# Low-rank weight pairs multiplied out on the chip ahead of their stage, and a cross-attention's query and output weights folded into its keys and values

**Trace summary.** How to read it: one execution, slowest core, us unless ns; L and a number is a source line. 1 busy time by engine, 2 the same in 40 slices (tenths; PEclk the granted TensorE clock), 3 DMA queues, 4 the chain that set the end, 5 groups by cost and what they waited for, 6 DMA issues and landing times.

```text
span 280.7 us, 5474 instructions; the slowest of 8 cores (273.9 to 280.7 us)
## 1 busy us (share of the span) xinstructions
PE 254.2 (91%) x1998; PEld 182.8 (65%) x1998; DVE 181.1 (65%) x651; ACT 145.8 (52%) x419; POOL 35.7 (13%) x74
## 2 busy tenths in 40 slices
PE   8859989999999997999998888989899998988996
PEld 3337647799999954656454435558677765457894
DVE  1325597657886679853645697935676046578996
ACT  2542568587888614967642256563565534423231
POOL 2022320100000400000112210011233010110000
PEclk9986999999999999999999999999999999999999
DMA  7559999300000037000000000000000000000000
GB/s 166 68 200 345 338 298 370 153 0 2 0 5 0 2 112 337 2 2 2 0 2 0 0 2 0 1 2 1 2 0 2 0 4 0 1 0 2 0 4 19
DMA packets 4353, 17.16 MB, mean 61 GB/s; under 512 B 1123, under 2 KB 2019, under 8 KB 3558
## 3 DMA queue, kind: packets, MB, share of 16 engines
q1 hardware_dynamic: 4326, 16.81, 18.3%
HBM read 16.67 MB, written 0.13 MB: 60 GB/s over the span
## 4 chain that ended last, share of the span: by engine, by line
PE 48%; DVE 32%; ACT 6%; issue 5%; DMA 4%; POOL 2%; SPq 2%; POOLq 0%; DVEq 0%; ACTq 0%
PE ps L949 6%; PE ps L922 5%; PE ps L950 5%; DVE smx L598 5%; PE ps L418 5%; DMA idx_i<-in_idx 4%; DVE p L602 4%; PE ps L509 3%; POOL rstd L401 2%; DVE xn L405 2%; DVE val L1058 2%; DVE st L393 2%; PE ps L525 2%; PE ps L531 2%; PE ps L429 2%
## 5 line engine op out<-in xcount | busy, mean ns | idle before, releaser
L418 PE MATMUL ps<-zeros_bf 128*128 128x512 bf16 x154 | 48.7, 390 | 0.0
L401 POOL TENSOR_TENSOR rstd<-ve,neghalf 128x1 f32<-128x1 f32 x36 | 19.9, 553 | 177.1 <-DVE ve L397 177.0
L949 PE MATMUL ps<-xnT,w_all 128*128 128x128 f32 x192 | 38.3, 281 | 0.4 <-DVE hT L1061 0.3
L950 PE MATMUL ps<-xnT,w_all 128*128 128x128 f32 x192 | 37.1, 275 | 0.0
L922 PE MATMUL ps<-w_all,hT 128*128 128x128 f32 x192 | 31.8, 280 | 2.3 <-DVE hT L1061 1.3
L949 PEld LDWEIGHTS ps<-xnT,w_all 128*128 128x128 f32 x192 | 29.2, 192 | 1.9 <-DVE hT L1061 1.0
L950 PEld LDWEIGHTS ps<-xnT,w_all 128*128 128x128 f32 x192 | 29.2, 192 | 0.0
L922 PEld LDWEIGHTS ps<-w_all,hT 128*128 128x128 f32 x192 | 26.0, 191 | 3.9 <-DVE acc L1102 2.2
L989 ACT ACTIVATE sg<-ps,gate_half 128x128 f32<-128x128 f32 x64 | 24.0, 375 | 8.5 <-PE ps L950 5.7
L1055 DVE SCALAR_TENSOR_TENSOR hT<-sg,val 128x128 f32<-128x128 f32 x64 | 17.3, 293 | 11.3 <-ACT val L990 11.0
L990 ACT ACTIVATE val<-ps,cols 128x128 f32<-128x128 f32 x64 | 24.0, 376 | 0.0
(11 more groups left out here) (293 smaller groups left out, 459.7 us busy)
## 6 DMA issues: line engine op xcount, KB each, us to landing
w_all<-in_w SPq DMA_DIRECT2D x4, 1536.0 KB, 22.0
w_all<-in_w SPq DMA_DIRECT2D x1, 3076.0 KB, 10.8
w_all<-in_w SPq DMA_DIRECT2D x1, 2048.0 KB, 31.6
w_all<-in_w SPq DMA_DIRECT2D x5, 256.0 KB, 21.6
w_all<-in_w SPq DMA_DIRECT2D x1, 768.0 KB, 26.7
w_all<-in_w SPq DMA_DIRECT2D x1, 512.0 KB, 6.1
w_all<-in_w SPq DMA_DIRECT2D x1, 400.0 KB, 25.5
wt<-in_qw SPq DMA_DIRECT2D x1, 384.0 KB, 22.3
```

Source lines behind the costliest of these rows:

```text
L401: nc.gpsimd.tensor_tensor(z.rstd, z.ve, neghalf[:, :], ALU.pow).then_inc(z.sem["rstd"], 1)
L418: nc.tensor.matmul(z.bank[bank][:, a:512], zeros_bf[:, 0:128], zeros_bf[:, a:512], start=True, stop=True)
L949: nc.tensor.matmul(gate_ps, m.weights(j, "gate"), z.xnT, start=True, stop=True)
L950: nc.tensor.matmul(value_ps, m.weights(j, "value"), z.xnT, start=True, stop=True).then_inc(z.sem["f_psum"], 1)
```

**Timings so far.**

| | before |
|---|---|
| device time, three runs | 278.13, 279.93, 280.53 us (median 279.93) |
| profiled execution | 282.59 us, span of the slowest core (core 2) 280.7 us |
| spans of cores 0 to 7 | 274.7, 275.6, 280.7, 274.9, 273.9, 276.3, 274.2, 275.9 us |
| granted TensorE clock | 1.0 on every core but core 2, with 0.988 (0.90 from 14 to 21 us, 0.61 from 21 to 28 us) |
| busy share of core 2 | PE 91%, PEld 65%, DVE 65%, ACT 52%, POOL 13% |
| fillers (line 418) | 154, 48.7 us busy, mean 390 ns |
| core 2, 222 to 248 us | PE 24.07, DVE 13.57, ACT 11.76, POOL 3.28 us busy of 26.00 |
| core 2, 133 to 165 us | PE 28.86, DVE 19.93, ACT 12.84, POOL 5.80 us busy of 32.00 |

**Task.**

```python
def _L2_ffn_ref(x, U1, V1, b1, U2, V2, b2):           # D_MODEL, D_FF, RANK = 128, 512, 32
    P = jnp.einsum('bsd,dr->bsr', x, U1)
    H = jax.nn.gelu(jnp.einsum('bsr,rf->bsf', P, V1) + b1)
    Q = jnp.einsum('bsf,fr->bsr', H, U2)
    return jnp.einsum('bsr,rd->bsd', Q, V2) + b2

def _L3_xattn_ref(k, v, q, Wk, Wv, bv, Wq, bq, Wo, bo):   # k = v = context (77 rows), one head
    kp = jnp.einsum('bsd,ed->bse', k, Wk)
    vp = jnp.einsum('bsd,ed->bse', v, Wv) + bv
    qp = jnp.einsum('bsd,ed->bse', q, Wq) + bq
    scores = jnp.einsum('bqd,bkd->bqk', qp, kp) / jnp.sqrt(128)
    probs = jax.nn.softmax(scores, axis=-1)
    ctx = jnp.einsum('bqk,bkd->bqd', probs, vp)
    return jnp.einsum('bqd,ed->bqe', ctx, Wo) + bo
...
    x = x + _L1_ffn_ref(_layernorm(x), ...)      # six quantised linear layers in a row, 128 x 128
    x = x + _L2_attn_ref(_layernorm(x), ...)
    x = x + _L2_xattn_ref(_layernorm(x), ctx_1024, ...)
    x = x + _L2_ffn_ref(_layernorm(x), ...)
    x = x + _L3_attn_ref(_layernorm(x), ...)
    x = x + _L3_xattn_ref(ctx_1024, ctx_1024, _layernorm(x), ...)
    x = x + _L3_ffn_ref(_layernorm(x), ...)      # eight experts
```

**Modification.** In the low-rank feed-forward the pairs U1 V1 (128 x 512) and U2 V2 (512 x 128) are multiplied out on the chip at the start of the second layer's feed-forward, U1 V1 by stream 0 and U2 V2 by stream 1, and copied into the place of the first block's weights (`low1`, `low2`). The block itself then takes four products in and four out. In the last cross-attention the query weights are multiplied with the keys and the output weights with the values, per stream; the query bias comes in by a product of its own, the output bias with the values, and the division by the sum of the exponentials is done with the residual. `TURNS` and `HUMS` are new throughout; the strings have 154 fillers before (84 and 70) and 136 after (73 and 63).

```diff
@@ -58,7 +58,7 @@
     ("L1_ffn", [("L1f_la", 768), ("L1f_lb", 768)]),
     ("L2_attn", [("L2a_wq", 128), ("L2a_wk", 128), ("L2a_wv", 128), ("L2a_wo", 128)]),
     ("L2_xattn", [("L2x_wkv", 2048), ("L2x_wq", 1024), ("L2x_wo", 1024)]),
-    ("L2_ffn", [("L2f_u1", 32), ("L2f_v1", 512), ("L2f_u2", 128), ("L2f_v2", 128)]),
+    ("L2_ffn", [("L2f_wide", 512), ("L2f_narrow", 128)]),
     ("L3_attn", [("L3a_wqkv", 384), ("L3a_wo", 128)]),
     ("L3_xattn", [("L3x_wq", 128), ("L3x_wk", 128), ("L3x_wv", 128), ("L3x_wo", 128)]),
     ("L3_ffn", [("L3f_wg", E3), ("L3f_x", E3 * X3)]),
...
@@ -170,33 +172,33 @@
 
 
 
-TURNS = [[0, 3, 1, 2, 8, 6, 1, 7, 1, 4, 1, 4, 6, 1, 1, 1, 7, 3, 1, 2, 1, 2, 1, 2, 1, 4, 6, 4, 1, 2, 1, 4, 2, 1, 2, 4, 11,
...
-HUMS = ['000000001000101010000010100101011101000001000001000000001100101011110001101101000001011010001000101101100000000100100010111000010011000111111111110000000000001000100000000000000110000111000000111110001000000100010010101110001010001111010',
...
+TURNS = [[0, 3, 4, 1, 2, 1, 3, 3, 2, 3, 4, 13, 1, 1, 10, 2, 2, 3, 1, 10, 1, 3, 6, 2, 2, 11, 15, 1, 3, 7, 1, 6, 1, 2, 1,
...
+HUMS = ['0000011010110100101000111001110110010000000001000000000001000000011000000000000000001010000100000010000000001100111100100101110100100111111101111100000000000001010000000000000100010010000001111010010010000100001000000000001110011110101',
...
 HUM_START = 20
...
@@ -288,6 +294,9 @@
         wide = w_all[:, free_at:free_at + NB * (8 * SC + HX * DX)]
         assert free_at + NB * (8 * SC + HX * DX) <= WSPAN["L0_ffn"][1]
 
+        low1 = w_all[:, LOW_AT:LOW_AT + 512]
+        low2 = w_all[:, LOW_AT + 512:LOW_AT + 1024]
+
         class Stream:
 
 
...
@@ -432,10 +441,10 @@
             act.wait_ge(*at("xnT_psum", k))
             nc.scalar.copy(dst, z.bank[bank][:, 0:128]).then_inc(z.sem["xnT_ready"], 1)
 
-        def bias_pe(dst, name, a=0):
+        def bias_pe(dst, name, a=0, n=128):
 
             at, _ = RAT[name]
-            nc.tensor.matmul(dst, ones_bf[:, :], rows_bf[:, at + a:at + a + D], start=True, stop=False)
+            nc.tensor.matmul(dst, ones_bf[:, 0:n], rows_bf[:, at + a:at + a + D], start=True, stop=False)
 
         def residual_dve(dve, at, z, src):
             dve.wait_ge(*at("y_psum", 1))
...
@@ -1143,11 +1152,32 @@
             bias_pe(y, "L1f_bias", i * 128)
             nc.tensor.matmul(y, lhs, un(wt, i), start=False, stop=True).then_inc(z.sem["y_psum"], 1)
 
+        def low_rank_pe(pe, at, z):
+
+            for other in streams:
+                pe.wait_ge(*other.at("L1_attn")("x_done", 1))
+            if z.i == 0:
+                nc.tensor.matmul(z.bank[1][:, :], w("L2f_narrow")[0:RANK, :], w("L2f_wide")[0:RANK, :], start=True,
+                                 stop=True).then_inc(low_psum[z.i], 1)
+            else:
+                for b in range(4):
+                    ins = nc.tensor.matmul(z.bank[1][:, b * D:(b + 1) * D], w128("L2f_wide", b)[RANK:2 * RANK, :],
+                                           w("L2f_narrow")[RANK:2 * RANK, :],
+                                           start=True, stop=True)
+                ins.then_inc(low_psum[z.i], 1)
+
+        def low_rank_act(act, at, z):
+
+            act.wait_ge(low_psum[z.i], 1)
+            nc.scalar.copy(low1 if z.i == 0 else low2, z.bank[1][:, :]).then_inc(low_set[z.i], 1)
+
         def l1_ffn_pe(pe, at, z):
-            yield
-            yield from hums(z, 1, 5)
+            low_rank_pe(pe, at, z)
+            yield
+            yield from hums(z, 0, 5)
             flip_pe(pe, at, z, z.xn)
             yield
+            pe.wait_ge(low_set[z.i], 1)
             for blk in range(3):
                 yield from hums(z, 1, 2)
                 l1_linear_pe(pe, at, z, z.xnT, 2 * blk, 2 * blk + 1)
...
@@ -1164,6 +1194,7 @@
                     yield
 
         def l1_ffn_act(act, at, z):
+            low_rank_act(act, at, z)
             yield
             flip_act(act, at, z, z.xnT)
             yield
...
@@ -1530,54 +1561,39 @@
             flip_pe(pe, at, z, z.xn)
             yield
             yield from hums(z, 3, 2)
+            for made in low_set:
+                pe.wait_ge(made, 1)
             pe.wait_ge(*at("xnT_ready", 1))
-            nc.tensor.matmul(z.bank[3][0:RANK, 0:S], w("L2f_u1"), z.xnT, start=True, stop=True).then_inc(z.sem["q_psum"], 1)
-            yield
-            pe.wait_ge(*at("q_ready", 1))
             for b in range(4):
-                ins = nc.tensor.matmul(z.bank[b // 2][:, (b % 2) * S:(b % 2 + 1) * S], w128("L2f_v1", b)[0:RANK, :],
-                                       z.qT[0:RANK, :], start=True, stop=True)
+                ins = nc.tensor.matmul(z.bank[b // 2][:, (b % 2) * S:(b % 2 + 1) * S], un(low1, b), z.xnT, start=True, stop=True)
                 if b % 2:
                     ins.then_inc(z.sem["f_psum"], 1)
             yield
+            yield from hums(z, 3, 2)
+            y = z.bank[2][:, 0:D]
+            bias_pe(y, "L2f_b2")
             for b in range(4):
-                yield
-                yield from hums(z, 2, 1)
                 pe.wait_ge(*at("f_ready", b + 1))
-                ins = nc.tensor.matmul(z.bank[3][0:RANK, 0:S], w("L2f_u2", b * RANK, b * RANK + RANK), un(z.f, b),
-                                       start=(b == 0), stop=(b == 3))
-            ins.then_inc(z.sem["o_psum"], 1)
-            yield
-            yield from hums(z, 1, 2)
-            pe.wait_ge(*at("oT_ready", 1))
-            bias_pe(z.bank[2][:, 0:D], "L2f_b2")
-            nc.tensor.matmul(z.bank[2][:, 0:D], z.oT[0:RANK, :], w("L2f_v2")[0:RANK, :], start=False,
-                             stop=True).then_inc(z.sem["y_psum"], 1)
-            yield
+                ins = nc.tensor.matmul(y, un(z.f, b), un(low2, b), start=False, stop=(b == 3))
+                if b == 3:
+                    ins.then_inc(z.sem["y_psum"], 1)
+                yield
+                yield from hums(z, 3, 1)
 
         def l2_ffn_act(act, at, z):
             yield
             flip_act(act, at, z, z.xnT)
-            yield
-            act.wait_ge(*at("q_psum", 1))
-            nc.scalar.copy(z.qT[0:RANK, :], z.bank[3][0:RANK, 0:S]).then_inc(z.sem["q_ready"], 1)
             yield
             for b in range(4):
                 act.wait_ge(*at("f_psum", b // 2 + 1))
                 nc.scalar.activation(un(z.f, b), z.bank[b // 2][:, (b % 2) * S:(b % 2 + 1) * S], ACT.Gelu_apprx_tanh,
                                      bias=col("L2f_b1", b)).then_inc(z.sem["f_ready"], 1)
                 yield
-            act.wait_ge(*at("o_psum", 1))
-            nc.scalar.copy(z.oT[0:RANK, :], z.bank[3][0:RANK, 0:S]).then_inc(z.sem["oT_ready"], 1)
-            yield
 
         def l2_ffn_dve(dve, at, z):
             x_stats_dve(dve, at, z)
             yield
             normed_dve(dve, at, z, z.x, z.xn)
-            yield
-            yield
-            yield
             yield
             residual_dve(dve, at, z, z.bank[2][:, 0:D])
             yield
...
@@ -1676,51 +1692,56 @@
 
 
         def l3_xattn_pe(pe, at, z):
-            kT, v, pT = z.kT[:, 0:SC], z.xm[0:SC, :], z.f[0:SC, 0:S]
+            kT, vT, qk, vw = z.kT[:, 0:SC], z.qT[:, 0:SC], z.oT[:, 0:SC], z.xm[0:SC, :]
 
             pe.wait_ge(*at("x_done", 0))
-            nc.tensor.matmul(z.bank[0][:, 0:SC], w("L3x_wk"), z.ctxT, start=True, stop=True).then_inc(z.sem["k_psum"], 1)
-            nc.tensor.matmul(z.bank[1][0:SC, 0:D], z.ctxT, w("L3x_wv"), start=True, stop=True).then_inc(z.sem["v_psum"], 1)
-            yield
-            yield from hums(z, 3, 4)
+            nc.tensor.matmul(z.bank[0][:, 0:SC], w("L3x_wk"), z.ctxT, start=True, stop=True).then_inc(z.sem["c_psum"], 1)
+            nc.tensor.matmul(z.bank[1][:, 0:SC], w("L3x_wv"), z.ctxT, start=True, stop=True).then_inc(z.sem["c_psum"], 1)
+            yield
+            yield from hums(z, 3, 1)
+            pe.wait_ge(*at("c_ready", 1))
+            nc.tensor.matmul(z.bank[0][:, 0:SC], w("L3x_wq"), kT, start=True, stop=True).then_inc(z.sem["c_psum"], 1)
+            yield
+            yield from hums(z, 3, 1)
+            pe.wait_ge(*at("c_ready", 2))
+            bias_pe(z.bank[1][0:SC, 0:D], "L3x_bo", n=SC)
+            nc.tensor.matmul(z.bank[1][0:SC, 0:D], vT, w("L3x_wo"), start=False, stop=True).then_inc(z.sem["c_psum"], 1)
+            yield
+            yield from hums(z, 3, 3)
             flip_pe(pe, at, z, z.xn)
+            yield
+            pe.wait_ge(*at("c_ready", 3))
+            nc.tensor.matmul(z.bank[0][:, 0:SC], q_bias[:, :], kT, start=True, stop=False)
             yield
             yield from hums(z, 3, 2)
             pe.wait_ge(*at("xnT_ready", 1))
-            nc.tensor.matmul(z.bank[3][:, 0:S], w("L3x_wq"), z.xnT, start=True, stop=True).then_inc(z.sem["q_psum"], 1)
-            yield
-            yield from hums(z, 2, 2)
-            pe.wait_ge(*at("q_ready", 1))
-            pe.wait_ge(*at("k_ready", 1))
```

(98 more changed lines are left out.)

**After the run.** Change in run time: -1.6%.

The changed kernel takes 275.50 us (median of 6 runs, 274.59 to 276.21) against 279.91 us (6 runs) for the kernel before. The ratio is 0.984, with a 95% interval of 0.9807 to 0.9873: faster by 1.6%.

What follows compares the result with a forecast made beforehand. The prediction took the number of dependent steps per stream's chain as the bound, not TensorE's work. The sum was 279.9 - 4.3 + 0.8 = 276.4 us, taken as 276.5, range 272.8 to 280.2 us.

Steps and rivals of the forecast that it cites:

- What bounds the stages: Third layer's low-rank feed-forward and last cross-attention: fillers make TensorE look full; the number of chain steps counts, not TensorE's work.
- The cross-attention's term: Last cross-attention, per stream: query product and copy 0.95 us, copy and output product 1.07 us, one scaling pass about 0.3 us removed.
- The context's added products and copies: Folding keys and values adds one product and two copies per stream; they need only the context and fit behind the normalisation.
- The low-rank term: Third layer's feed-forward, per stream: product to rank 32 and copy, 0.75 us, copy and product back up, 1.28 us, removed.
- The charge: Second layer's feed-forward: multiplying out the pairs adds products and a wide copy; stream 0's delay stream 1, costing 0.8 us.
- "No bias" from the new order: The walk through both streams, newly ordered everywhere, was expected to bring no bias but a scatter of some 2 us.
- The strongest way to a slower kernel: 18 fewer fillers and streams meeting differently: a second clock dip like core 2's near 25 us gives about 283 us.

**Why the prediction was right, and which term it mis-sized.**

**The main cause.** The change makes the kernel 1.6% faster (ratio 0.984, 0.9807 to 0.9873), and the larger part of it is the last cross-attention: its chain of dependent steps became 2.5 us shorter on the leading stream and 2.4 us on the trailing one. With the cross-attention's fold alone, and the new order from that block on, the kernel took 277.93 us against 280.17 (ratio 0.9905, 0.9857 to 0.9953), and cores at the full clock ended 2.3 us earlier. With the low-rank pairs multiplied out alone, and the new order from the second layer's feed-forward to that block, it took 278.16 us (ratio 0.9953, 0.9915 to 0.999), 1.2 us earlier. With neither, but the new order of the stages ahead, it took 280.73 us (ratio 1.0027, 0.999 to 1.0064). So each fold gains with the order of its own stretch, and reordering the front does not. What the order alone would bring in the two later stretches was not run; for the cross-attention the timelines show the removed steps one by one, for the low-rank stretch the shares stay open.

**What bounds the stages: right for the cross-attention, in part for the low-rank block.** The prediction said that TensorE is full of fillers there and that the number of steps in the chain counts. On cores with the full clock the last cross-attention fell from 8.7 to 6.2 us on the leading stream and from 8.2 to 5.8 us on the trailing one, with TensorE busy 90% of the span, as before (91%). In the low-rank block real products of the other stream held up the trailing one.

**The cross-attention's term: right in size, by luck in one part.** Expected were 2.3 us per stream: 0.95 for the query's product and copy, 1.07 for those of the output, 0.3 for the scaling. Measured were 2.5 and 2.4 us. On the trailing stream's timeline the first two are 0.95 and 1.05 us, but the third is 0.8: with the division moved to the residual, the sum and the reciprocal left the chain together with the scaling, and the transpose starts 0.05 us behind the exponential instead of 0.86. About 0.3 us is lost again at the end of the block: the next normalisation starts 0.60 us behind the residual step's start, where it was 0.32, because steps of the leading stream stand between them on VectorE. The context's added products and copies fitted behind the normalisation, as forecast.

**The low-rank term: wrong in its parts.** Expected were 2.0 us on each stream: 0.75 for the narrow product and copy at the start, 1.28 for the copy and product back up at the end. A charge of 0.8 us for multiplying the pairs out stood against it. The leading stream gained 2.8 us in the block, the trailing one 0.8 us. The start was priced right: on the trailing stream it gained 0.7 us (from the copy of the transposed input to the wide products it was 1.08 us and is 0.41). The end was not: from the last activation to the residual it was 1.84 us and is 1.59, a gain of 0.25 us and not 1.28. Between the two, from the wide products to the end of the last activation, 0.2 us was lost (1.88 and 2.07). The 1.28 us had been read off one stream's timeline as if all of it were the chain's own, though the product back up waited there from 230.39 to 230.94 us behind products of the leading stream and its own bias. After the change such products and a filler still stand there: the last activation ends at 226.22 us and the last product at 227.76 us. What was a wait for a copy became a wait for the other stream.

The charge was somewhat high, its mechanism right. With the pairs left unmultiplied in the changed kernel the leading stream's feed-forward of the second layer took 20.0 us instead of 20.4, and the trailing stream entered it 12.4 us behind the leading one instead of 12.9. So the products cost either stream about 0.5 us. The trailing stream's block is 1.6 us longer than in the kernel before with the products or without them, because of the order, and the two blocks behind it give back 1.4 us each. From the start of that feed-forward to the end of the low-rank one the trailing stream gained 2.0 us and the leading one 1.6 us, where the prediction's sum had 1.2. Of the trailing stream's 2.0 us, 1.2 lie in three blocks whose steps are as many as before. With the pairs left unmultiplied the same three blocks gained 0.5 us.

**"No bias" from the new order: half right.** Moving whole orders between kernels showed how much hangs on it. Both folds in the old order took 287.35 us (ratio 1.0197), and the old steps in the new order came out 3.85% slower than the kernel before. A fold's gain is therefore one of steps and order together. The front of the new order costs 0.9 us at the full clock and brings a drop of the clock.

**The strongest way to a slower kernel: it happened in part.** The prediction feared a second dip of the clock from the missing fillers, at 283 us. A dip came, at 103 to 104 us, on five of eight cores, but it cost about 1.7 us and not 5. With five fillers in the 1.3 us for which TensorE waited there, 31 of 32 cores kept the full clock, their spans fell from 272.7 us (median, with the drop) to 270.6 us, and the kernel took 273.60 us. The 5 us read before, on core 2, held more than the clock. Its chain waits for a load, `idx_i`, that landed 12.3 us after its issue (7.1 us on core 0), and TensorE runs dry before its clock falls at 19.65 us (the chain's piece, start and length in us, then two windows of core 2 in the kernel before):

```profile
6.41 12.30 DMA idx_i<-in_idx
```

```profile
16.00:18.00 2.00, 0.46 (x16) 0.19 (x8) 0.51 (x3) 0.00 (x0) 0.00 (x0) 1.00 0.27 83
18.00:20.00 2.00, 0.52 (x9) 0.20 (x9) 0.92 (x4) 1.26 (x2) 0.71 (x2) 0.91 1.08 403
```

The slowest core of the changed kernel, core 4, had the same: the load took 13.8 us, the clock fell at 23.9 us. So that dip follows a late load, and the number of fillers has no part in it that a run shows.

**How the sum closes.** The prediction had the last stage start about 4 us earlier, less the 0.8 us. It starts 4.4 us earlier on the leading stream and 3.1 us on the trailing one, and the end moves by the mean of the two, 3.8 us in the profiled executions (275.1 to 271.0 us, 4.1 us, over all spans at the full clock). In this last stage the two streams share engines that are busy with the work of both (TensorE 20.5 and VectorE 20.7 us of 24), and there a gain on one stream alone has counted by half: in seven kernels, all those whose streams enter it 2.5 to 3.8 us apart, the span ends 32.8 to 33.0 us after the midpoint of the two entries. That 3.5 us was forecast and about 4 measured is partly luck: the end of the low-rank block was priced 1.0 us too high on the trailing stream and the front's 0.9 us were not in the sum, while the leading stream gained more than forecast and the blocks between the folds gave time back.

The three parts tried alone give -2.3, -1.2 and +0.9 us, together -2.6 where the whole change gives -4.1. The other 1.5 us lie where the old and the new order were joined. On the trailing stream the last self-attention took 1.0 us more than before with the cross-attention's fold alone and 0.35 us more with the low-rank pairs alone, but 0.6 us more with the whole change. With the pairs alone the second layer's feed-forward took 20.8 us where the whole change has 20.6. With the front alone the trailing stream entered it 13.4 us behind the leading one, and the leading one took 20.8 us for it, where both whole kernels have 12.9 and 20.3 to 20.4.

**What to carry to other kernels.**

Where filler work hides how idle an engine is, count dependent steps and price them from one step's input to the next step's start; a product and its copy out of PSUM cost 0.7 to 1.1 us here. Include the steps that only feed a removed one: the sum and the reciprocal left with the scaling. Price a step at the end of a chain by what else stands in the queue there, since the time of a removed step may pass to the neighbour stream's work. Where both streams fill the engines of the last stage, take the mean of the two gains and not one of them. When an order is fixed at build time, change steps and order together, test a part with the whole stretch of order made for it, and look for idle stretches that the new order opens.

**What the runs showed of the hardware.**

A short idle stretch is enough to bring TensorE's clock down, and not on every core. TensorE stood still for 1.3 us from 101.8 us of core 0's span and was busy 0.76 of 2 us; 0.4 to 1.3 us after it had started again the clock granted to five of eight cores was 0.50 (1.2 GHz) for 3.4 to 10.2 us, while the three others, with the same stretch, kept 1.00. The Trainium skill, TensorE: Matmul & The Clock Gate, section What's actually happening, says that "the default state is throttled, and activity releases the throttle", and the fillers agree: 1.25 us of products with zeros in that place kept the clock up on 31 of 32 cores.

Which cores drop goes with the start of their clock record. In the profiled executions of the five kernels that have this stretch (the changed one, and those with the front reordered, the whole order exchanged under the old steps, the cross-attention's fold taken back and the pairs left unmultiplied), the clock fell in or just behind the stretch on all 24 cores whose record begins 3.9 to 5.7 us into the span, and on none of the 16 where it begins later (5.8 to 7.2 us). With the fillers in place four of eight cores had an early record, and none of them fell. What sets the start of the record stays open.

The spread between cores of one program is largely that of the clock. At the full clock the kernel before ends within 274.1 to 276.0 us on 127 core spans; the 49 others have a median of 278.1 us, and in 18 of the 22 runs the slowest core, which sets the time, was one of them. In the profiled execution it had lost the clock behind the late load, not behind a stretch like the one above.
